# A vision tower on one core: the pointwise product three steps behind the first convolution, and three kinds of copies issued from one queue

## The chip, the cores and the metric

The kernel runs on one core of one Trainium2 chip. The time is device microseconds of one launch, the median of three runs: 2635.43 us (2634.55 to 2638.87). All data are 32-bit floats, or the reduced form fp32r that the tensor engine multiplies faster.

## The reference

64 images of 3 x 112 x 112 go through a convolutional stem, an attention layer and a mixture of four experts. The change touches the stem alone:

```
x = gelu(conv3x3(x, w0) * s0 + b0)                 # 12 channels, 112 x 112
# 7 x 7 regions of 16 x 16 pixels, each with its own weights:
y = gelu(depthwise3x3(region) * sdw + bdw)
x = gelu(pointwise1x1(y) * spw + bpw + region)     # the residual
x = gelu(conv4x4 stride 4 (x, w1))                 # 48 channels, 28 x 28
x = gelu(conv2x2 stride 2 (x, w2))                 # 48 channels, 14 x 14
tokens = conv2x2 stride 2 (x, w3)                  # 192 channels, 7 x 7 = 49 tokens
```

After it come attention (32 pairs of images) and the experts, which the change leaves as they are.

## The kernel before, in words

`conv_phase` works in 49 regions r = 7 gy + g, row gy of the grid and place g in it, all 64 images at once. Five engines run their own programs and meet at semaphores; the order on each engine is written out by hand as a loop over steps.

On the tensor engine a step holds the first convolution of region `step` (L633, L635: 27 matmuls), the depthwise convolution of region `step - 1` (L655: 72 small matmuls) and the pointwise product of region `step - 2` (L671: 56). At certain steps one more job stands in it: half of a grid row's strided 4 x 4 convolution (L695, after the pointwise product, at g = 6 for four regions and at g = 2 of the next row for three), the second convolution (L714, g = 3) and the third (L723, g = 4). Results go to two sets of three PSUM banks in turn (`bank_sets`), so a job waits until the job two before it has been read out.

The scalar engine follows in the same steps: `first_gelu` (L276) writes the activated region into G, which has two slots by parity; `depthwise_gelu` (L283) writes D, two slots; `last_gelu` (L294) comes after the residual sum; `strided_gelu` (L302) and `second_gelu` (L307) where those jobs are. The vector engine splits the next region's pixels into two fp32r parts (L508, L510), builds the depthwise and pointwise weight matrices (L527 to L558) and then adds bias and residual to the pointwise product (`add`, L568).

Two arrays change their layout by a copy from SBUF to SBUF. G goes to GQ (the residual; `move_residual`, L316, four DMAs of 192 KB, slot g + 1) and D to DQ (the input of the pointwise product, two slots; L237, four DMAs of 192 KB). The scalar engine issues the residual's copies, after the depthwise activations of its step. The sync engine issues the rows of x for the next grid row (`image_rows`, L208 to L214; one channel of one half of the images per step at g = 0 to 5: 224 KB and two of 14 KB), and after them the copies of D, which wait for `dw_act` (D written) and for `pw_mm` (the slot of DQ read). Each of these two engines has a queue of its own: q1 is the sync engine's, q10 the scalar engine's.

Semaphores that the prediction's steps touch: `c0_act`, `dw_act`, `c1_act` count activations, `pw_mm` and `c1_mm` matmul jobs, `pw_add` the residual sums, `gx` and `dq` the landed copies to GQ and DQ by parity, `x_split` the split regions.

Of the kernel before, what the change touches and what calls it, by code (L numbers as in the profile page):

```python
# [20 lines left out]
P = 128  # L21
IMAGES, CIN, SIDE = 64, 3, 112
GRID = 7
# [4 lines left out]
REGIONS = GRID * GRID  # L28
# [8 lines left out]
KS = KLO + KX  # L37
XW = SIDE + 2
GW = RS + 2
LAST_STEP = REGIONS + 1  # L40
NREG = HALF * RS
Q = RS // 4
SLOT = 64
# [2 lines left out]
GROUPS = ((0, 4), (4, 7))  # L46


def strided_at(step):

    found = [(gy, 0) for gy in range(GRID) if step == GRID * gy + 6]
    return found + [(gy, 1) for gy in range(GRID) if step == min(GRID * gy + 9, LAST_STEP)]


def bank_sets():

    order = []
    for step in range(LAST_STEP + 1):
        if step < REGIONS:
            order.append(("c0", step))  # L60
        if 1 <= step <= REGIONS:
            order.append(("dw", step - 1))
        if step >= 2:
            order.append(("pw", step - 2))
        order += [("c1", x) for x in strided_at(step)]
    return {job: 3 * (n % 2) for n, job in enumerate(order)}

# [5 lines left out]
def conv_phase(nc, a, XT, Y1, ident):  # L73

    x = a["x"]
    with ExitStack() as ctx:
# [12 lines left out]
        G = sb("G", [P, 2, HALF, 3, RS])  # L89
        GQ = sb("GQ", [P, GRID + 1, 3 * NREG])  # L90
        DQ = sb("DQ", [P, 2, 3 * NREG])
        D0 = sb("D0", [P, 3, NREG])

        D = (D0, space[:, 4480:6016].rearrange("p (t n) -> p t n", t=3))
# [61 lines left out]
        x_cleared = sem("x_cleared")  # L156
        x_loaded = sem("x_loaded")
        x_hi = sem("x_hi")
        x_split = sem("x_split")
# [6 lines left out]
        c0_act = sem("c0_act")  # L166
# [20 lines left out]
        def wait(eng, s, n):  # L187

            if n > 0:
                eng.wait_ge(s, n)  # L190
# [10 lines left out]
        @block.sync  # L201
        def _(sp):
            def image_rows(gy, h, c):
                first, last = gy == 0, gy == GRID - 1
                src = x[h * HALF:(h + 1) * HALF, c]
                p = KLO * h + c * HALO
                dst = X[:, gy % 2, :, 1:1 + SIDE]
                sp.dma_start(dst[p + 1:p + 1 + RS], src[:, RS * gy:RS * gy + RS, :].rearrange("b y x -> y b x")).then_inc(x_loaded, 16)  # L208

                if not first:  # L210
                    sp.dma_start(dst[p:p + 1], src[:, RS * gy - 1:RS * gy, :].rearrange("b y x -> y b x")).then_inc(x_loaded, 16)

                if not last:
                    sp.dma_start(dst[p + HALO - 1:p + HALO],  # L214
                                 src[:, RS * gy + RS:RS * gy + RS + 1, :].rearrange("b y x -> y b x")).then_inc(x_loaded, 16)
                else:
                    sp.dma_start(dst[p + HALO - 1:p + HALO],
                                 zrow[0:1, :].unsqueeze(1).broadcast_to([1, HALF, SIDE])).then_inc(x_loaded, 16)

            sp.wait_ge(x_cleared, 1)  # L220
            for h in range(2):
                for c in range(CIN):
                    image_rows(0, h, c)
            for step in range(REGIONS + 1):
                gy, g = step // GRID, step % GRID
                if step < REGIONS:
                    if gy < GRID - 1 and g < 6:
                        if g == 0:
                            sp.wait_ge(x_split, GRID * gy + 1)
                            sp.wait_ge(x_cleared, 2)  # L230
                        image_rows(gy + 1, g // CIN, g % CIN)
                if step >= 1:
                    r = step - 1
                    sp.wait_ge(dw_act, 3 * (r + 1))
                    wait(sp, pw_mm, 3 * (r - 1))
                    for q in range(4):
                        sp.dma_start(DQ[32 * q:32 * q + 32, r % 2, :],  # L237
                                     D[r % 2][q:P:4, :, :].rearrange("p t n -> p (t n)")).then_inc(dq[r % 2], 16)
            sp.wait_ge(dq[1], 64 * (REGIONS // 2))
            load_attention_weights(sp.dma_start, a, Y1, next_loaded)  # L240
            sp.wait_ge(next_loaded, 16 * 4)

        @block.scalar
        def _(act):
# [62 lines left out]
                    act.activation(H2[:, h, :, :], ps[:, 6 + h, 0:448].rearrange("p (b x) -> p b x", b=HALF),  # L307
                                   ACT.Gelu, bias=b2v[:, 0:1]).then_inc(c2_act, 1)

            def move_residual(r):  # L310
                gy, g = r // GRID, r % GRID
                act.wait_ge(c0_act, 3 * (r + 1))
                if gy and g < GRID - 1:
                    act.wait_ge(c1_mm, 2 * (gy - 1) + (1 if g + 1 < GROUPS[0][1] else 2))
                for q in range(4):
                    act.dma_start(GQ[32 * q:32 * q + 32, g + 1, :],  # L316
                                  G[q:P:4, r % 2, :, :, :].rearrange("p b t x -> p (b t x)")).then_inc(gx[r % 2], 16)

            for step in range(LAST_STEP + 1):
                if step < REGIONS:  # L320
                    first_gelu(step)
                if step >= 10 and step % GRID == 3:
                    second_gelu(step // GRID - 1)
                if 1 <= step <= REGIONS:
                    depthwise_gelu(step - 1)
                if step < REGIONS:
                    move_residual(step)
                if step >= 2:
                    last_gelu(step - 2)
                for gy, k in strided_at(step):  # L330
                    strided_gelu(gy, k)
            second_gelu(GRID - 1)
# [60 lines left out]
        def _(dve):  # L393
# [178 lines left out]
            for step in range(LAST_STEP + 1):  # L572
                if step + 1 < REGIONS:
                    split(step + 1)
                if step < REGIONS:
                    depthwise_matrices(step)
                if 1 <= step <= REGIONS:
                    pointwise_matrices(step - 1)
                if step >= 2:
                    add(step - 2)  # L580
                if step >= 11 and step % GRID == 4:
                    tokens(step // GRID - 1)
            tokens(GRID - 1)

# [1 line left out]
        def _(pe):  # L586
# [34 lines left out]
            def first_conv(r):  # L621
                base = BANKS["c0", r]
                pe.wait_ge(x_split, r + 1)
                if r < 3:
                    wait(pe, c0_act, 3 * r)
                if strided_at(r - 1):
                    pe.wait_ge(pw_add, 3 * (r - 2))
                else:
                    wait(pe, dw_act, 3 * (r - 1))
                taps = [(pw, px, kx) for kx in range(3) for pw, px in ((0, 0), (0, 1), (1, 0))]  # L630
                for n, (pw, px, kx) in enumerate(taps):
                    for h, rows in enumerate(XR):
                        mm(ps[:, base + h, :], W0[rows, pw, kx, :], XS[rows, r % 2, px, :, kx:kx + RS], start=(n == 0), stop=(n == 8))  # L633
                for n, (pw, px, kx) in enumerate(taps):
                    ins = mm(ps[:, base + 2, :], W0B[:, pw, kx, :], XS[:, r % 2, px, :, kx:kx + RS], start=(n == 0), stop=(n == 8))  # L635
                ins.then_inc(c0_mm, 1)

            def depthwise(r):
                base = BANKS["dw", r]
                pe.wait_ge(wd_ok, r + 1)  # L640
                pe.wait_ge(c0_act, 3 * (r + 1))
                if r == 1:
                    pe.wait_ge(dw_act, 3)
                for gy, k in strided_at(r):
                    pe.wait_ge(c1_act, 8 * gy + 4 * (k + 1))
                wait(pe, pw_add, 3 * (r - 1) if r == REGIONS - 1 or not strided_at(r) else 0)
                for kx in (1, 0, 2):
                    lo, hi = max(0, 1 - kx), min(RS, RS + 1 - kx)
                    for q in range(4):
# [8 lines left out]
            def pointwise(r):  # L658
                base = BANKS["pw", r]
                pe.wait_ge(wp_ok, r + 1)  # L660
                pe.wait_ge(c0_act, 3 * min(r + 3, REGIONS))
                if r == REGIONS - 2:
                    pe.wait_ge(c1_act, 8 * GRID - 4)
                if r == REGIONS - 1:
                    pe.wait_ge(dw_act, 3 * REGIONS)
                pe.wait_ge(dq[r % 2], 64 * (r // 2 + 1))

                def blocks(src, to, w, start, stop):
# [14 lines left out]
            def strided_conv(gy, k):  # L683
                lo, hi = GROUPS[k]
                wait(pe, c3_dve, 4 * gy)
                pe.wait_ge(dw_act, 3 * min(GRID * gy + (6, 9)[k], REGIONS))
                pe.wait_ge(g3, 3 * (gy * GRID + hi))

                def part(kx, rest, start, stop):
# [36 lines left out]

            for step in range(LAST_STEP + 1):
                if step < REGIONS:
                    first_conv(step)
                if step >= 10 and step % GRID == 3:  # L730
                    second_conv(step // GRID - 1)
                if step >= 11 and step % GRID == 4:
                    third_conv(step // GRID - 1)
                if 1 <= step <= REGIONS:
                    depthwise(step - 1)
                if step >= 2:
                    pointwise(step - 2)
                for gy, k in strided_at(step):
                    strided_conv(gy, k)
            second_conv(GRID - 1)  # L740
# [939 lines left out]
```

## Time and profile before

| | |
|---|---|
| median of three runs | 2635.43 us |
| profiled execution, and its span | 2636.61 us, 2634.9 us |
| tensor engine matmuls busy | 2355.2 us, 89% |
| vector / scalar engine busy | 1302.2 us / 1151.7 us, 49% / 44% |
| packets on q1, on q10, as a share of 16 DMA engines' span | 16.4%, 10.3% |
| issue to landing of one 192 KB copy, median | G to GQ 5.9 us, D to DQ 9.2 to 9.3 us |

The same profile in 40 slices of 65.9 us; the stem is the first 13 of them. Each digit is the busy share in tenths, PEclk the granted clock of the tensor engine:

```
PE   2898999898997874189999999999999999999998
DVE  5343343333431235455555555555555555555554
ACT  0355454544543220244544545445454444544444
PEclk9899999999998885599999999999999999999999
DMA  5888889987874000400000000000000000000000
```

The row DMA is the mean busy share of the 16 DMA engines: they work in the stem and hardly after it.

### The profile page before, as it was taken

Reading aid. Unit: us, or ns where it says so; the run is one execution under the profiler, and the core shown is the slowest. Engines: PE = TensorE matmul, PEld = TensorE weight load, DVE = VectorE, ACT = ScalarE, POOL = GpSimd, SP = SyncE. Lnnn points to the kernel's source line nnn. Section 1 sums busy time; section 2 is a strip of 40 time slices with the busy share of each in tenths; the row PEclk is TensorE's granted clock in tenths of the full one; section 3 lists DMA queues with packets and bytes.
Section 4 is the critical chain, followed back from the end, with each engine's and each line's share of the span. In section 5 each row is a group of like instructions: output and inputs, shape, how many; then the busy total and the mean of one; then the engine's idle time right before and its main releaser. Section 6 shows DMA issues by size and latency. Waiting matters only on the chain.

```text
span 2634.9 us, 54100 instructions
## 1 busy us (share of the span) xinstructions
PE 2355.2 (89%) x20387; PEld 1560.1 (59%) x20387; DVE 1302.2 (49%) x3188; ACT 1151.7 (44%) x1701; POOL 138.2 (5%) x241
## 2 busy tenths in 40 slices
PE   2898999898997874189999999999999999999998
PEld 1444444444553443167777777777777777777776
DVE  5343343333431235455555555555555555555554
ACT  0355454544543220244544545445454444544444
POOL 3000000000000000200000000000000000000000
PEclk9899999999998885599999999999999999999999
DMA  5888889987874000400000000000000000000000
GB/s 27 109 124 117 113 119 121 119 120 102 118 106 73 0 0 0 106 1 4 1 1 2 1 2 1 1 2 1 2 1 1 2 1 2 1 2 1 1 2 3
DMA packets 67605, 99.85 MB, mean 38 GB/s; under 512 B 45873, under 2 KB 53586, under 8 KB 67487
## 3 DMA queue, kind: packets, MB, share of 16 engines
q1 hardware_dynamic: 47256, 59.32, 16.4%
q10 hardware_dynamic: 20233, 38.86, 10.3%
q8 instruction: 88, 1.44, 0.3%
q14 instruction: 28, 0.23, 0.1%
HBM read 18.58 MB, written 2.41 MB: 8 GB/s over the span
## 4 chain that ended last, share of the span: by engine, by line
PE 48%; ACT 6%; issue 2%; DVE 1%; SPq 0%; DMA 0%; ACTq 0%; POOL 0%; POOLq 0%; DVEq 0%
PE psf L1429 12%; PE psf L1419 11%; PE psf L1462 9%; PE psf L1443 7%; PE psf L1454 3%; PE psf L1435 2%; ACT L1518 2%; ACT L1513 2%; ACT C L1510 1%; PE psf L1459 1%; PE psf L1468 1%; ACT HF L1518 1%; PE psf L1471 1%; DVE ZT L1614 1%; SPq L1329 0%
## 5 line engine op out<-in xcount | busy, mean ns | idle before, releaser
L1518 ACT ACTIVATE HF<-psf 128x768 f32<-128x768 f32 x512 | 387.1, 808 | 258.2 <-PE psf L1419 257.7
L1429 PE MATMUL psf<-HF,CT 128*64 128x384 f32 x2048 | 386.8, 499 | 0.6 <-DVE YT L1584 0.6
L1419 PE MATMUL psf<-R,FD 64*128 64x384 f32 x3072 | 339.1, 352 | 7.8 <-ACT HF L1518 7.8
L568 DVE SCALAR_TENSOR_TENSOR GQ<-ps,TQB,GQ 128x512 f32<-128x512 f32 x147 | 101.7, 746 | 468.4 <-PE ps L671 421.6
L1462 PE MATMUL psf<-FW,YT 128*128 128x384 f32 (+1 forms) x1280 | 291.8, 357 | 1.8 <-DVE LT L1600 1.8
L1443 PE MATMUL psf<-FW,ZT 128*128 128x192 f32 x1536 | 291.9, 325 | 0.7 <-DVE ZT L1614 0.7
L1462 PEld LDWEIGHTS psf<-FW,YT 128*128 128x128 f32 (+1 forms) x1280 | 211.1, 188 | 135.0 <-issue 133.0
L1419 PEld LDWEIGHTS psf<-R,FD 64*128 64x128 f32 x3072 | 256.7, 185 | 53.0 <-issue 37.1
L1443 PEld LDWEIGHTS psf<-FW,ZT 128*128 128x128 f32 x1536 | 259.0, 189 | 2.7 <-issue 1.8
L1611 DVE COPY ZS<-psf 128x384 f32<-128x384 f32 x256 | 142.7, 557 | 237.7 <-PE psf L1429 236.4
L1575 DVE TENSOR_TENSOR R<-psf,R 128x384 fp32r<-128x384 f32 x256 | 142.8, 558 | 235.8 <-ACT R L1504 235.8
L1504 ACT ACTIVATE R<-psf 128x384 fp32r<-128x384 f32 x256 | 125.8, 492 | 295.7 <-PE psf L1462 295.7
L671 PE MATMUL ps<-DQ,WP 32*32 32x512 f32 x2744 | 169.3, 691 | 72.5 <-DMA DQ<-Y 37.1
L294 ACT ACTIVATE GQ<-GQ 128x512 f32<-128x512 f32 x147 | 157.3, 1135 | 141.1 <-DVE GQ L568 141.1
L1429 PEld LDWEIGHTS psf<-HF,CT 128*64 128x64 f32 x2048 | 124.3, 136 | 156.5 <-issue 156.4
L1614 DVE COPY ZT<-psf 128x384 f32<-128x384 f32 x256 | 142.5, 557 | 56.3 <-PE psf L1435 37.7
L671 PEld LDWEIGHTS ps<-DQ,WP 32*32 32x32 f32 x2744 | 74.8, 112 | 147.9 <-issue 136.9
L655 PE MATMUL ps<-G,WD 32*32 32x480 f32 (+1 forms) x3528 | 153.6, 581 | 2.8 <-ACT Y L302 2.8
L276 ACT ACTIVATE G<-ps,b0v 128x512 f32<-128x512 f32 x147 | 90.4, 685 | 112.5 <-PE ps L635 112.5
L633 PE MATMUL ps<-XS,W 54*128 54x512 f32 x882 | 132.1, 443 | 7.8 <-ACT G L276 3.4
L633 PEld LDWEIGHTS ps<-XS,W 54*128 54x128 f32 x882 | 85.3, 197 | 75.0 <-issue 52.4
L635 PE MATMUL ps<-XS,W0B 118*128 118x512 f32 x441 | 128.5, 438 | 0.0
(251 smaller groups left out, 2648.8 us busy)
## 6 DMA issues: line engine op xcount, KB each, us to landing
GQ<-G ACTq DMA_DIRECT2D x196, 192.0 KB, 5.9
DQ<-D SPq DMA_DIRECT2D x100, 192.0 KB, 9.2
DQ<-Y SPq DMA_DIRECT2D x96, 192.0 KB, 9.3
X<-in_x SPq DMA_DIRECT2D x42, 224.0 KB
out_tokens<-fo SPq DMA_DIRECT2D x64, 36.8 KB
FW<-in_fw SPq DMA_DIRECT2D x1, 2304.0 KB, 15.2
X<-in_x SPq DMA_DIRECT2D x72, 14.0 KB
C<-in_fw SPq DMA_DIRECT2D x2, 384.0 KB
```

The source lines that it names most:

```text
L294: act.activation(dst, src, ACT.Gelu).then_inc(g3, 1)
L633: mm(ps[:, base + h, :], W0[rows, pw, kx, :], XS[rows, r % 2, px, :, kx:kx + RS], start=(n == 0), stop=(n == 8))
L655: ins = mm(out, WD[of, r % 2, t, kx, :], v, start=(kx == 1), stop=(kx == 2))
L671: ins = mm(ps[of:of + 32, base + to, :], WP[m, r % 2, w, :], DQ[m, r % 2, NREG * src:NREG * src + NREG], start=start, stop=stop)
L1419: ins = mm(ps[:, HB + 2 * c + img, 0:HH], D[IMG[img], e % 2, pd, P * c:P * c + P], R[IMG[img], e % 2, pr, cols], start=(n == 0), stop=(n = ...
L1429: ins = mm(ps[IMG[img], ZB, 0:HH], CT[:, i // 2 % 2, c, IMG[img]], HF[:, 2 * (i % 2) + c, img, :], start=(c == 0), stop=(c == 1))
L1443: ins = mm(ps[:, OB, 0:E], ZT[:, i % 2, x, :], W2[:, 3 * i + x, :], start=(i + x == 0), stop=(i == STAGES - 1 and x == 2))
L1462: ins = mm(b[:, 0:HH], YT[0:rows, s, py, :], W1[0:rows, pw, HH * i:HH * i + HH], start=(n == 0), stop=(n == 4))
L1518: act.activation(HF[:, 2 * (i % 2) + c, :, :], ps[:, HB + 2 * c:HB + 2 * c + 2, 0:HH], ACT.Gelu_apprx_tanh).then_inc(h_act, 1)
L1575: dve.tensor_tensor(R[:, e % 2, 1, cols], b[:, 0:HH], R[:, e % 2, 0, cols].bitcast(F32), ALU.subtract).then_inc(m_cp, 1)
L1611: dve.tensor_copy(ZS[:, i % 2, :], ps[:, ZB, 0:HH]).then_inc(z_cp, 1)
L1614: dve.tensor_copy(ZT[:, i % 2, :, :], b[:, 0:3 * P].rearrange("p (x n) -> p x n", n=P)).then_inc(m_cp, 1)
```

## The change

The pointwise product of a region runs one step later, with region `step - 3`, and everything tied to it (its matrices, the sum, the last activation, the strided, second and third convolutions) moves a step too; the loop has one step more. The scalar engine issues no copy any longer. The sync engine issues all three kinds: in a step the residual of region `step` as soon as `first_gelu` is done, then the rows of x, then D of region `step - 1`. At g = 0 and g = 3 from the second grid row on (`held`) the residual comes last in the step instead, since its slot of GQ is read by a strided convolution at the end of that step. The waits for PSUM banks follow the new order.

```diff
-LAST_STEP = REGIONS + 1
+LAST_STEP = REGIONS + 2
...
-    found = [(gy, 0) for gy in range(GRID) if step == GRID * gy + 6]
-    return found + [(gy, 1) for gy in range(GRID) if step == min(GRID * gy + 9, LAST_STEP)]
+    found = [(gy, 0) for gy in range(GRID) if step == GRID * gy + 7]
+    return found + [(gy, 1) for gy in range(GRID) if step == min(GRID * gy + 10, LAST_STEP)]
...
+            def move_residual(r):
+                gy, g = r // GRID, r % GRID
+                sp.wait_ge(c0_act, 3 * (r + 1))
+                if gy and g < GRID - 1:
+                    sp.wait_ge(c1_mm, 2 * (gy - 1) + (1 if g + 1 < GROUPS[0][1] else 2))
+                for q in range(4):
+                    sp.dma_start(GQ[32 * q:32 * q + 32, g + 1, :],
+                                 G[q:P:4, r % 2, :, :, :].rearrange("p b t x -> p (b t x)")).then_inc(gx[r % 2], 16)
+
+            def move_depthwise(r):
+                sp.wait_ge(dw_act, 3 * (r + 1))
+                wait(sp, pw_mm, 3 * (r - 1))
+                for q in range(4):
+                    sp.dma_start(DQ[32 * q:32 * q + 32, r % 2, :],
+                                 D[r % 2][q:P:4, :, :].rearrange("p t n -> p (t n)")).then_inc(dq[r % 2], 16)
+
             for step in range(REGIONS + 1):
                 gy, g = step // GRID, step % GRID
...
+                held = step >= GRID and g in (0, 3)
+                if step < REGIONS and not held:
+                    move_residual(step)
+                if gy < GRID - 1 and g < 6:
+                    if g == 0:
+                        sp.wait_ge(x_split, GRID * gy + 1)
+                        sp.wait_ge(x_cleared, 2)
+                    image_rows(gy + 1, g // CIN, g % CIN)
                 if step >= 1:
...
+                    move_depthwise(step - 1)
+                if step < REGIONS and held:
+                    move_residual(step)
...
-                if step < REGIONS:
-                    move_residual(step)
-                if step >= 2:
-                    last_gelu(step - 2)
+                if step >= 3:
+                    last_gelu(step - 3)
...
-                if 1 <= step <= REGIONS:
-                    pointwise_matrices(step - 1)
-                if step >= 2:
-                    add(step - 2)
+                if 2 <= step <= REGIONS + 1:
+                    pointwise_matrices(step - 2)
+                if step >= 3:
+                    add(step - 3)
...
             def first_conv(r):
...
-                if r < 3:
+                if r < 4:
                     wait(pe, c0_act, 3 * r)
-                if strided_at(r - 1):
-                    pe.wait_ge(pw_add, 3 * (r - 2))
+                elif strided_at(r - 1):
+                    pe.wait_ge(pw_add, 3 * (r - 3))
                 else:
-                    wait(pe, dw_act, 3 * (r - 1))
+                    pe.wait_ge(dw_act, 3 * (r - 1))
...
             def pointwise(r):
                 base = BANKS["pw", r]
                 pe.wait_ge(wp_ok, r + 1)
-                pe.wait_ge(c0_act, 3 * min(r + 3, REGIONS))
-                if r == REGIONS - 2:
+                if r < REGIONS - 3:
+                    pe.wait_ge(c0_act, 3 * (r + 4))
+                elif r < REGIONS - 1:
+                    pe.wait_ge(pw_add, 3 * r)
+                else:
                     pe.wait_ge(c1_act, 8 * GRID - 4)
...
                 if 1 <= step <= REGIONS:
                     depthwise(step - 1)
-                if step >= 2:
-                    pointwise(step - 2)
+                if step >= 3:
+                    pointwise(step - 3)
```

## Rows read from the trace of the kernel before

**Rows 1.** Waits, whole run: engine, line, releaser: us in total, times, longest.
```profile
PE ps L671 <- DMA DQ<-Y: 37.1, 16, 4.3
PE ps L671 <- DMA DQ<-D: 34.0, 14, 7.1
```

**Rows 2.** Windows: length; busy of PE, PEld, DVE, ACT, POOL; clock, DMA share, GB/s.
```profile
66.97:176.12 109.15, 95.36 (x1184) 53.12 (x1185) 39.30 (x138) 47.43 (x65) 0.00 (x0) 0.91 0.81 115
176.12:799.86 623.74, 563.47 (x7898) 294.19 (x7897) 236.40 (x786) 307.69 (x417) 0.00 (x0) 0.96 0.85 116
799.86:861.50 61.64, 44.30 (x647) 21.44 (x643) 11.88 (x35) 23.39 (x31) 0.00 (x0) 0.86 0.36 57
...
273.77:382.26 108.49, 99.38 (x1398) 51.37 (x1391) 41.14 (x137) 53.92 (x73) 0.00 (x0) 0.95 0.87 117
```

**Rows 3.** Timeline, PE, a step that waited for nothing: start, us, what.
```profile
483.13 7.51 PE L695 MATMUL ps<-GQ,W 32*64 32x512 f32 x128
490.57 2.57 PE L633 MATMUL ps<-XS,W 54*128 54x512 f32 x18
...
501.19 2.59 PE L633 MATMUL ps<-XS,W 54*128 54x512 f32 x18
```

**Rows 4.** Timeline, PE, the other jobs of a grid row.
```profile
312.91 5.80 PE L695 MATMUL ps<-GQ,W 32*64 32x384 f32 x128
...
323.68 3.38 PE L714 MATMUL ps<-Y,W 64*64 64x448 f32 x32
...
337.54 3.33 PE L723 MATMUL ps<-Y,W 128*96 128x224 f32 x16
```

**Rows 5.** Timeline, PE, pointwise products after a short and a long wait.
```profile
310.20 2.78 PE L671 MATMUL ps<-DQ,WP 32*32 32x512 f32 x56 [0.52 <-DMA DQ<-D]
```
```profile
405.12 5.34 PE L671 MATMUL ps<-DQ,WP 32*32 32x512 f32 x56 [4.11 <-DMA DQ<-D]
```

**Rows 6.** Timeline, the step before that wait: scalar engine, and both queues' issues.
```profile
387.38 1.85 ACT L276 ACTIVATE G<-ps,b0v 128x512 f32<-128x512 f32 x3 [2.53 <-PE ps L635]
...
390.48 1.12 ACTq L316 DMA_DIRECT2D GQ<-G  x2
...
392.28 2.48 SPq L237 DMA_DIRECT2D DQ<-D  x4
...
394.81 0.59 SPq L208 DMA_DIRECT2D X<-in_x  x1
```

**Rows 7.** DMA view, 398.7 to 401.5 us: packets, rate; the queue's share.
```profile
DMA packets 97, 0.40 MB, mean 143 GB/s; under 512 B 32, under 2 KB 32, under 8 KB 97
...
q1 hardware_dynamic: 95, 0.39, 101.4%
```

**Rows 8.** DMA view, 402.5 to 405 us, rows of x.
```profile
DMA packets 508, 0.30 MB, mean 119 GB/s; under 512 B 492, under 2 KB 492, under 8 KB 508
```

**Rows 9.** Timeline, DVE: the end of a split, and of the matrices after it.
```profile
411.19 0.45 DVE L508 CAST XS<-X 118x576 fp32r<-118x576 f32 x1
411.68 0.76 DVE L510 TENSOR_TENSOR XS<-X,XS 118x576 fp32r<-118x576 f32 x1
...
414.84 0.18 DVE L558 TENSOR_TENSOR WP<-TQ,mH 128x32 f32<-128x32 f32 x1
```

**Rows 10.** Timeline, the start: first rows of x issued, first G, the third region.
```profile
66.85 0.32 SPq L208 DMA_DIRECT2D X<-in_x  x1
...
75.68 1.85 ACT L276 ACTIVATE G<-ps,b0v 128x512 f32<-128x512 f32 x3
```
```profile
89.89 4.21 PE L633 MATMUL ps<-XS,W 54*128 54x512 f32 x18 [2.03 <-ACT D L283]
```

**Rows 11.** Timeline, PE, the end of the stem.
```profile
820.76 4.38 PE L655 MATMUL ps<-G,WD 32*32 32x512 f32 x72 [2.78 <-ACT Y L302]
...
834.80 5.34 PE L671 MATMUL ps<-DQ,WP 32*32 32x512 f32 x56 [7.09 <-DMA DQ<-D]
...
842.87 7.30 PE L695 MATMUL ps<-GQ,W 32*64 32x384 f32 x128 [2.73 <-ACT GQ L294]
```

More of the change, by code:

```diff
@@ L62, in bank_sets @@
             order.append(("dw", step - 1))
-        if step >= 2:
-            order.append(("pw", step - 2))
+        if step >= 3:
+            order.append(("pw", step - 3))
         order += [("c1", x) for x in strided_at(step)]
@@ L223, in _ @@
                     image_rows(0, h, c)
+            def move_residual(r):
[12 more added lines that the diff above has]
+                                 D[r % 2][q:P:4, :, :].rearrange("p t n -> p (t n)")).then_inc(dq[r % 2], 16)
             for step in range(REGIONS + 1):
                 gy, g = step // GRID, step % GRID
-                if step < REGIONS:
[L227 to L231, printed above, removed]
-                if step >= 1:
[L233 to L238, printed above, removed]
+                held = step >= GRID and g in (0, 3)
[6 more added lines that the diff above has]
+                    image_rows(gy + 1, g // CIN, g % CIN)
+                if step >= 1:
+                    move_depthwise(step - 1)
+                if step < REGIONS and held:
+                    move_residual(step)
             sp.wait_ge(dq[1], 64 * (REGIONS // 2))
@@ L308, in second_gelu @@
                                    ACT.Gelu, bias=b2v[:, 0:1]).then_inc(c2_act, 1)
[L310 to L317, printed above, removed]
             for step in range(LAST_STEP + 1):
@@ L321, in _ @@
                     first_gelu(step)
-                if step >= 10 and step % GRID == 3:
+                if step >= 11 and step % GRID == 4:
                     second_gelu(step // GRID - 1)
@@ L325, in _ @@
                     depthwise_gelu(step - 1)
-                if step < REGIONS:
-                    move_residual(step)
-                if step >= 2:
-                    last_gelu(step - 2)
+                if step >= 3:
+                    last_gelu(step - 3)
                 for gy, k in strided_at(step):
@@ L576, in _ @@
                     depthwise_matrices(step)
-                if 1 <= step <= REGIONS:
-                    pointwise_matrices(step - 1)
-                if step >= 2:
-                    add(step - 2)
-                if step >= 11 and step % GRID == 4:
+                if 2 <= step <= REGIONS + 1:
+                    pointwise_matrices(step - 2)
+                if step >= 3:
+                    add(step - 3)
+                if step >= 12 and step % GRID == 5:
                     tokens(step // GRID - 1)
@@ L641, in depthwise @@
                 pe.wait_ge(c0_act, 3 * (r + 1))
[L642 to L646, printed above, removed]
+                if r < 3 or r == REGIONS - 1:
+                    wait(pe, dw_act, 3 * r)
+                elif strided_at(r):
+                    for gy, k in strided_at(r):
+                        pe.wait_ge(c1_act, 8 * gy + 4 * (k + 1))
+                else:
+                    pe.wait_ge(pw_add, 3 * (r - 2))
                 for kx in (1, 0, 2):
@@ L660, in pointwise @@
                 pe.wait_ge(wp_ok, r + 1)
-                pe.wait_ge(c0_act, 3 * min(r + 3, REGIONS))
-                if r == REGIONS - 2:
+                if r < REGIONS - 3:
+                    pe.wait_ge(c0_act, 3 * (r + 4))
+                elif r < REGIONS - 1:
+                    pe.wait_ge(pw_add, 3 * r)
+                else:
                     pe.wait_ge(c1_act, 8 * GRID - 4)
-                if r == REGIONS - 1:
-                    pe.wait_ge(dw_act, 3 * REGIONS)
                 pe.wait_ge(dq[r % 2], 64 * (r // 2 + 1))
@@ L685, in strided_conv @@
                 wait(pe, c3_dve, 4 * gy)
-                pe.wait_ge(dw_act, 3 * min(GRID * gy + (6, 9)[k], REGIONS))
+                pe.wait_ge(dw_act, 3 * min(GRID * gy + (7, 10)[k], REGIONS))
                 pe.wait_ge(g3, 3 * (gy * GRID + hi))
@@ L729, in _ @@
                     first_conv(step)
-                if step >= 10 and step % GRID == 3:
+                if step >= 11 and step % GRID == 4:
                     second_conv(step // GRID - 1)
-                if step >= 11 and step % GRID == 4:
+                if step >= 12 and step % GRID == 5:
                     third_conv(step // GRID - 1)
@@ L735, in _ @@
                     depthwise(step - 1)
-                if step >= 2:
-                    pointwise(step - 2)
+                if step >= 3:
+                    pointwise(step - 3)
                 for gy, k in strided_at(step):
```

## Prediction, made before the changed kernel was run

> **What bounds the kernel now.** The stem is the only part that the change touches, so I first cut the span in windows [rows 2]: from the first convolution at 66.97 us to 861.50 us is the stem, 794.5 us; the 1773.4 us from there to the span's end stay as they are. In the stem the matmuls are busy for 88 to 92% of each window and the vector and scalar engines for at most half, so the tensor engine is first in line. The next view is the list of waits [rows 1]: the tensor engine's only large wait is the pointwise product (L671) waiting for the copy of D to DQ, 37.1 + 34.0 = 71.1 us over 30 times. The third view is the timeline, which says what a wait costs beyond itself. A pointwise product that waited 0.52 us takes 2.78 us; one that waited 4.11 us takes 5.34 us for the same 56 matmuls [rows 5]: its matmuls stream at the lower of the clock's two levels, 1.2 instead of 2.4 GHz, and the granted clock over a whole grid row is 0.95 instead of 1.00 [rows 2].
>
> So I work with a floor of the tensor engine. A step that waited for nothing takes 501.19 - 490.57 = 10.62 us [rows 3]. A grid row is seven of them and four more jobs, 7.51 us [rows 3] and 5.80, 3.38 and 3.33 us [rows 4]: 74.3 + 20.0 = 94.4 us. The trace has 108.5 us for it [rows 2]. The 14.1 us between are waits for DQ (71.1 us over the stem is near 10 us a row) and slow matmuls behind them.
>
> The second resource is the DMA engines. In that same row they are busy for a share of 0.87, which is 94.4 us of packets, and they move 117 GB/s x 108.5 us = 12.7 MB [rows 2]. While q1 alone is at work it gets 143 GB/s at a share of 1.01 [rows 7], rows of x 119 GB/s [rows 8]. At 143 GB/s the row's bytes take 89 us. Both engines' needs, 89 to 94 us and 94.4 us, are almost the same: the tensor engine can lose its waits, but the DMA engines will then have next to no idle time.
>
> **The change, part by part.** *The pointwise product a step later.* Before, D of region r is issued when its activation is done and the product stands one first convolution and one depthwise convolution later. In the rows, the residual is issued at 390.48 us, D at 392.28 us, and the product starts at 405.12 us, 12.8 us after the issue [rows 5, 6]. The two copies are 8 x 192 KB = 1.57 MB, 11.0 us at 143 GB/s, so some 1.3 us pass before the first packet and 1 to 2 us after the last. After the change a further step of 10.62 us or more stands between. I follow one plain step from its start at 0: first convolution to 5.0, G activated at 7.0 (1.85 us of scalar work [rows 6]), depthwise product to 8.1, D activated at 10.1, pointwise product to 10.6. D is issued then, since it waits for `pw_mm` of the product that has just run; its own product starts at 10.62 x 2 + 8 = 29.2. Behind it in the queue stand the residual (issued 7.0, packets 8.4 to 13.9) and a strip of x (2.1 to 2.4 us) in front, then D's own 5.5 us: it lands near 23.5. Margin 5.7 us where there was a wait of 4.
>
> *Over a grid row.* A plain step asks 11.0 + 2.1 = 13.1 us of the DMA engines in 10.6 us, so the queue falls behind in g = 1, 2 and catches up in the four steps with an additional job. Going through all seven (new lengths 18.1, 10.6, 10.6, 16.4, 14.0, 14.0, 10.6), with 5.5 us a copy and 2.4 us a strip, every copy of D lands 5 us or more before its product, G's slot is free 8 us before `first_gelu` needs it, and the row's last copy ends at 112.5, where the next held residual may begin at 113.6. The thinnest place is the sixth strip of x: it lands near 89.6, the split after it takes 1.2 us and all vector work up to the sum 3.8 us [rows 9], and the next row's first convolution wants the split at 93.7. It holds by 3 us.
>
> *Held residuals.* At g = 0 and 3 the residual starts 8 to 11 us later than an unheld one would. It is needed two steps on, 8 us after it lands; cost 0. If that cover went, it would be a wait of ACT's `first_gelu` and so of the next depthwise product.
>
> *Issues moved from ACT's queue to SP's.* SP issues 4 + 3 + 4 DMAs a step; four took 2.48 us and one 0.59 us [rows 6], so 6.7 us of 10.6. Behind a waiting SP instruction stand only other issues to the same queue. An issue that is slow because the queue is full has work in front of it, so it opens no hole. What can open one is SP standing at `c1_mm` (held) with nothing queued: 1 to 3 us a row of DMA idle, part of the count above. On ACT the issues lay beside activations; taking them away gains 0, with bounds of 0 and 2.4 us a step that nothing waits for, since ACT has 54 us of work in a row of 108 [rows 2].
>
> *Sum for the middle.* Window 176.12 to 799.86 is 40 steps, before and after with the same jobs: 40 x 10.62 + 5 x 7.51 + 6 x (5.80 + 3.38 + 3.33) = 537.4 us against 623.7, at most 86 us. Two resources each at 95% or more don't mesh without small waits. Bounds for that: 0 a row, and 6.6 us a row, if the DMA engines need their 94.4 us of packets and stand idle for 2.8 us before each of the two held residuals and 1 us more. I take 1.1 us a row, 6 us in all, nearest to the byte count at 143 GB/s, because the excess of the share over 1 (1.01 at full rate [rows 7]) shows that packets overlap and the 94.4 counts some time twice. Middle: -80 us.
>
> *Start* (66.97 to 176.12, 109.2 us). The third region's convolution no longer waits 2.03 us for D [rows 10]. Five plain steps come one after another with no additional job, so here the DMA queue does limit. It also starts later: the first strips of x were issued at 66.85 us and now stand behind the first residual, whose G is written at 77.5 [rows 10]. From 79 us on the queue has residual, strip (2.1 us here), residual, strip, D and so on with hardly a hole, 13.1 us a region, while the steps, from the fourth at 98.5 on, last 10.6 us. So D of regions 2 and 3 comes 2 to 3 us late each, the sixth strip lands near 149 and the first convolution of grid row 1, due at 146 and in need of the 1.2 us split, waits 5 us for it. Without waits the eighth step would end at 159 (98.5 + 4 x 10.6 + 18.1); with them at 168.5: -7.5 us. Bounds 0 and -17.
>
> *End* (799.86 to 861.50). The last pointwise product waits 7.09 us and then runs 2.56 us too long, the last strided half 1.50 us too long, and a depthwise product waits 2.78 us behind a strided half and runs 1.3 us too long [rows 11]: 15.2 us. In the new order 2.8 + 7.5 + 2.8 us of matmuls stand between the last D and its product, whose copy needs some 11 us with what is queued in front, and the depthwise product stands ahead of the strided half. About 1 us of wait stays, and the chain of the last sum, strided, second and third convolution and their activations is as it was. -11.5 us, bounds -5 and -15.
>
> Total -80 - 7.5 - 11.5 = -99 us on the profiled execution's 2636.6 us: 2537.6; the median of the runs lies 1.2 us below that execution, so 2536 to 2537.
>
> **Two rules of the Trainium skill.** The rate on which this rests is 143 GB/s with the engines' share at 1.01 [rows 7]. The Trainium skill, page "DMA: Bandwidth & Descriptors", section "Specifications", gives 435 GB/s as the ceiling of the path to SBUF. By that figure a row's 12.7 MB would be an estimated 29 us, the DMA engines would never bind, and the sum would be -6 us for the middle and -7 us for the start better, near 2524. The trace does not agree, and the measurement decides. In the traced step packets of both queues were under way together [rows 6], which bears on the second rule: the same page, section "Queues, rings and completion order", says that an engine takes packets from its waiting queues in turn. By that rule D used to advance beside the residual, and on one queue it must wait for all of it and for the strip; that is the 7.9 us which the walk through the step already has in it, and it makes the second rival below possible.
>
> **Rivals.** *The DMA engines become the bound.* For it: share 0.87 already [rows 2]. Against: the bytes at the full rate need 5 us less than the tensor engine. A row then takes 94.4 + 6.6 = 101 us, the middle gives (108.5 - 101) x 5.7 = 43 us, start and end 18: 2575. *The strips of x come late each row*, as at the start, since they now stand behind the residual: 5 us a row, x 5.7 = 28 us less gain, 2565. For it: only 3 us of margin. *The wait only moves*, to D's or G's two slots, which did not grow: `depthwise_gelu` of r needs D of r - 2 landed. For it: the slots are unchanged. Against: that landing is the one for which the product waits anyway, with 5 us of margin. 2635. *Slower: one queue does not carry what two did.* The same engines must serve residual, x and D in one order. For it: 119 GB/s where the rows of x run alone [rows 8], and no row shows the residual on q1. Against: 143 GB/s on q1 with D [rows 7]. It decides at 12.7 MB / 108.5 us = 117 GB/s; at 105 GB/s a row takes 121 us, +12.5 x 5.7 = 71 us, and 10 us more at the start: 2705 with the end's gain.
>
> **Chances and range.** Forecast 0.61, DMA bound 0.18, late strips 0.10, moved wait 0.05, one slow queue 0.06. The forecast's own range is 2522 (no allowance, and 9 us more at the start) to 2555. The range reaches up over the DMA-bound case and down to the floor: 2520 to 2582. About 0.2% (5 us) is what a measurement of this kernel can tell from no change: faster 0.89, the same 0.05, slower 0.06.
>
> **What would show it.** Right: L671's waits for DQ under 15 us in all; PE's granted clock 0.99 or more from the second grid row on; a grid row near 95.5 us with a DMA share near 0.97; the stem ending near 762 us. DMA-bound: waits for DQ stay at several us a row with a share at 1. Late strips: DVE's split (L508) waits for x once a row, and PE's first convolution behind it. Wrong altogether: a rate on q1 under 117 GB/s with the residual in it, or ACT waiting at L276 or L283 for a copy.

## The result, and the profile after

| | before | after |
|---|---|---|
| median, us | 2634.99 (2629.42 to 2638.87, 4 runs) | 2561.42 (2557.67 to 2565.02, 4 runs) |
| ratio of the two | | 0.9722, 95% interval 0.9699 to 0.9746 |
| span of the profiled execution, us | 2634.9 | 2561.4 |

The change takes off 73.6 us; 99 were forecast (2536 to 2537). The time lies in the range of 2520 to 2582, and 6 us above the forecast's own range of 2522 to 2555.

The waits of the tensor engine in the stem come first, as they did before [rows 1]. Columns as there.

```profile
PE ps L702 <- issue: 8.3, 5, 3.7
PE ps L678 <- issue: 7.8, 4, 4.9
PE ps L637 <- issue: 6.3, 2, 4.5
PE ps L702 <- ACT GQ L309: 4.2, 1, 4.2
...
PE ps L661 <- issue: 1.6, 1, 1.6
```

(Lines have moved: L637 and L639 are the first convolution, L661 the depthwise one, L678 the pointwise product, L702 the strided halves.) No wait for DQ is left of 71.1 us. In its place stand 24.0 us in which the engine waits for nothing that the profile shows, in the middle of groups of matmuls.

Windows of the changed kernel, cut at the same matmuls as [rows 2]: start, middle, end and four grid rows.

```profile
66.99:166.50 99.51, 88.14 (x1129) 50.32 (x1129) 41.97 (x147) 45.04 (x61) 0.00 (x0) 0.95 0.88 131
166.50:732.45 565.95, 548.46 (x7904) 315.22 (x7896) 229.70 (x762) 306.64 (x417) 0.00 (x0) 0.98 0.89 126
732.45:787.30 54.85, 45.49 (x700) 23.07 (x699) 16.48 (x49) 27.22 (x35) 0.15 (x1) 0.91 0.46 71
268.56:367.76 99.20, 96.35 (x1398) 55.37 (x1390) 41.24 (x137) 53.93 (x73) 0.00 (x0) 0.98 0.93 129
367.76:464.44 96.68, 95.14 (x1397) 54.23 (x1389) 41.34 (x137) 54.05 (x73) 0.00 (x0) 1.00 0.93 132
464.44:565.71 101.27, 96.11 (x1397) 54.43 (x1389) 41.34 (x137) 53.98 (x73) 0.00 (x0) 0.98 0.91 126
565.71:667.04 101.33, 97.51 (x1397) 56.92 (x1389) 41.23 (x137) 53.87 (x73) 0.00 (x0) 0.97 0.87 123
```

| part | before | after | gain | forecast |
|---|---|---|---|---|
| start, to the eighth step's end | 109.2 | 99.5 | 9.6 | 7.5 |
| middle, 40 steps | 623.7 | 566.0 | 57.8 | 80 |
| end, to the last matmul's result | 61.6 | 54.9 | 6.8 | 11.5 |

A grid row takes 96.7 to 101.3 us here (108.5 before, 95.5 forecast, 94.4 by the floor), and the share of time in which the DMA engines are busy is 0.87 to 0.93, so they have idle time in every row (the rows of the kernel before had 0.87 to 0.88). What remains to be explained are the 28.6 us by which the middle exceeds its floor of 537.4.

The timeline of the tensor engine shows one of the gaps. The strided half at g = 3 runs 99 of its 128 matmuls, stands still and goes on:

```profile
198.99 5.11 PE L702 MATMUL ps<-GQ,W 32*64 32x384 f32 x99
207.83 2.86 PE L702 MATMUL ps<-GQ,W 32*64 32x384 f32 x29 [3.74 <-issue]
```

A semaphore is waited for at the start of a half and in its middle, but not after 99 matmuls. The DMA view names what else arrives: packets of the kind `instruction`. Over the middle window (packets; for each queue its packets, MB and share of the engines' time):

```profile
DMA packets 33532, 71.56 MB, mean 126 GB/s; under 512 B 23216, under 2 KB 23216, under 8 KB 33455
...
q8 instruction: 62, 1.02, 1.1%
```

1.02 MB in 62 packets is 16 KB each, and 64 bytes for each of the 7904 + 7896 matmuls and weight loads that the window counts: from this match of counts q8 is taken to carry the tensor engine's own instructions, some 256 a packet. The same view for 200 to 204 us, just before the gap, and for 204 to 206.3 us:

```profile
DMA packets 560, 0.46 MB, mean 116 GB/s; under 512 B 519, under 2 KB 519, under 8 KB 560
...
q1 hardware_dynamic: 560, 0.46, 104.7%
```
```profile
q1 hardware_dynamic: 196, 0.32, 115.5%
q8 instruction: 1, 0.02, 5.3%
```

From 200 to 204 us only q1 moves anything, mostly rows of x; the instruction packet moves between 204.1 and 206.0, and matmuls start again at 207.83. The other seven gaps marked issue in the middle look the same: each ends 1.4 to 1.8 us after an instruction packet has landed. That is theory A: **the tensor engine runs out of instructions, because the packet that brings the next ones is late behind the copies.** Theory B was that a strided half (256 instructions in 6 us) uses them up too fast, whatever the DMA engines do.

### The profile page after: what moved, and what is told of

The parts are those of the page before. It is cut to its first block, busy times and chain, and to the rows that moved or that the text cites. A ratio compares the mean times of both kernels' runs of the same rounds, so it can differ in the third digit from the quotient of the medians.

```text
span 2561.4 us, 54097 instructions
## 1 busy us (share of the span) xinstructions
PE 2336.7 (91%) x20387; PEld 1582.6 (62%) x20387; DVE 1302.8 (51%) x3188; ACT 1152.2 (45%) x1701; POOL 138.2 (5%) x241
## 4 chain that ended last, share of the span: by engine, by line
PE 50%; ACT 6%; issue 2%; DVE 1%; SPq 0%; DMA 0%; ACTq 0%; POOL 0%; POOLq 0%; DVEq 0%
PE psf L1436 13%; PE psf L1426 11%; PE psf L1469 9%; PE psf L1450 7%; PE psf L1461 3%; PE psf L1442 2%; ACT L1525 2%; ACT L1520 2%; ACT C L1517 1%; PE psf L1466 1%; PE psf L1475 1%; ACT HF L1525 1%; PE psf L1478 1%; DVE ZT L1621 1%; SPq L1336 0%
## 5 line engine op out<-in xcount | busy, mean ns | idle before, releaser
L678 PE MATMUL ps<-DQ,WP 32*32 32x512 f32 x2744 | 158.3, 593 | 7.8 <-issue 7.8
L661 PE MATMUL ps<-G,WD 32*32 32x480 f32 (+1 forms) x3528 | 152.4, 576 | 1.6 <-issue 1.6
L637 PE MATMUL ps<-XS,W 54*128 54x512 f32 x882 | 134.1, 448 | 12.1 <-issue 6.3
L637 PEld LDWEIGHTS ps<-XS,W 54*128 54x128 f32 x882 | 86.7, 199 | 74.2 <-issue 51.4
L639 PE MATMUL ps<-XS,W0B 118*128 118x512 f32 x441 | 128.5, 438 | 0.0
L1442 PE MATMUL psf<-ident,ZS 128*128 128x128 f32 x768 | 125.7, 273 | 0.0
```

The lines of the kernel that those rows point to most:

```text
L661: ins = mm(out, WD[of, r % 2, t, kx, :], v, start=(kx == 1), stop=(kx == 2))
L678: ins = mm(ps[of:of + 32, base + to, :], WP[m, r % 2, w, :], DQ[m, r % 2, NREG * src:NREG * src + NREG], start=start, stop=stop)
L1442: ins = nc.tensor.transpose(b[:, P * x:P * x + P], ZS[:, i % 2, P * x:P * x + P], ident[:, :])
```

## The experiments

All times are medians; each ratio is to the kernel before on the same chip.

**One part alone: the third step of distance, the residual still on the scalar engine's queue.** In `move_residual` all `sp.` are `act.` again, called from the scalar engine's loop:

```diff
                 if 1 <= step <= REGIONS:
                     depthwise_gelu(step - 1)
+                if step < REGIONS and not held:
+                    move_residual(step)
                 if step >= 3:
                     last_gelu(step - 3)
+                if step < REGIONS and held:
+                    move_residual(step)
```

> The changed kernel, but the scalar engine issues the residual's copies again, after the depthwise activations (at the held steps after the last activation). If the third step of distance is the cause of the gain, this keeps nearly all of it: 2555 to 2575 us, with the tensor engine's waits for DQ gone. If the single queue carries part of it, it comes out 15 us or more above the changed kernel (2576 or more).

2586.86 us, ratio 0.9818 (0.9794 to 0.9843). The distance alone brings 1.8% of the 2.8%. The waits for DQ are gone (1.6 us left), but its middle, 585.3 us, has 25.9 us of waits marked issue.

**The other part alone: the queue, at the old distance.** `move_residual(step)` is called first in the sync engine's step of the kernel before.

> The kernel before, but the sync engine issues the residual as soon as the region is activated, then the rows of x, then D. If the distance is the cause, the product still waits for DQ about 1 to 4 us a step and more, since D now stands behind the rows of x: 2625 to 2665 us. If the queue is the cause, 2600 us or less.

2641.11 us, ratio 1.0032 (1.0017 to 1.0047): 0.3% slower. The waits for DQ are 78.8 us here, 71.1 before:

```profile
PE ps L670 <- DMA DQ<-D: 49.0, 13, 7.1
PE ps L670 <- DMA DQ<-Y: 29.8, 9, 5.7
```

The loss stands at the start: 118.8 us against 109.2; the middle takes 621.9 us against 623.7. So the queue is of use only together with the distance: parts of 45 us saved and 9 us lost give 74 us saved.

**Less load, the same tensor program.** Two kernels take different bytes away from the changed kernel: one the loads of x for grid rows 2 to 6 (the vector engine's wait for them goes too), one two thirds of each residual copy from the second grid row on. What is missing is computed from stale data; the tensor engine's work is the same.

```diff
-                if gy < GRID - 1 and g < 6:
+                if gy < 1 and g < 6:
```

> The changed kernel without the loads of x for grid rows 2 to 6 (those rows are computed from stale pixels; all other work stays): 12% fewer bytes on the DMA engines, the same instructions on the tensor engine. Theory A, the tensor engine stands still in the middle of a group of matmuls because a 16 KB packet of its own instructions is late behind the copies: the gaps marked issue fall to under 5 us in the middle of the stem, its grid rows take 94 to 96 us, total 2535 to 2548. Theory B, the instructions come late because the strided halves use them up fast, whatever the DMA engines do: the gaps stay at g = 3, total 2555 to 2565.

```diff
+                    w, b = (480, 10) if gy else (3 * NREG, HALF)
-                    sp.dma_start(GQ[32 * q:32 * q + 32, g + 1, :],
-                                 G[q:P:4, r % 2, :, :, :].rearrange("p b t x -> p (b t x)")).then_inc(gx[r % 2], 16)
+                    sp.dma_start(GQ[32 * q:32 * q + 32, g + 1, 0:w],
+                                 G[q:P:4, r % 2, 0:b, :, :].rearrange("p b t x -> p (b t x)")).then_inc(gx[r % 2], 16)
```

> The changed kernel, but from grid row 1 on each residual copy moves 10 of 32 images (the rest of the slot is stale): 30% fewer bytes, from SBUF to SBUF instead of from HBM, same tensor engine program. Theory A: gaps marked issue under 3 us in the middle, grid rows 94 to 95 us, total 2533 to 2545. Theory B: gaps stay, 2555 to 2565. If e3 removes the gaps and this one does not, it is reads of HBM or small packets that hold up the instructions, not the load as such.

2533.59 us, ratio 0.9616 (0.9593 to 0.9640), and 2534.14 us, 0.9612 (0.9589 to 0.9635). Their middle windows:

```profile
167.20:702.90 535.70, 534.29 (x7906) 311.67 (x7898) 228.93 (x762) 306.40 (x417) 0.00 (x0) 1.00 0.75 120
```
```profile
171.60:707.30 535.70, 534.29 (x7906) 311.75 (x7898) 228.95 (x762) 306.38 (x417) 0.00 (x0) 1.00 0.52 92
```

Both have 535.7 us, every grid row 94.0 or 94.1 us, no wait of the tensor engine at all in the window and a granted clock of 1.00. Theory A stands; B falls, since the same 15,800 instructions are used up as fast. The packet of the gap shown above can be followed in both. The strided half starts at almost the same time in e3_no_strips (198.99 in the changed kernel), and runs through:

```profile
199.11 5.80 PE L702 MATMUL ps<-GQ,W 32*64 32x384 f32 x128
```

Its instruction packet begins at 197.2 us there and at 204.1 us in the changed kernel, 6.9 us later; once begun it takes 1.5 and 1.9 us. The packet before it begins 2.1 us later (193.8 against 191.8). So the time is lost before the packet begins to move, and most of it at this one packet. The comparison also gives the account of the changed kernel's middle: 566.0 - 535.7 = 30.3 us are 16.0 us of gaps marked issue (8.1 + 6.1 + 1.8) and 548.46 - 534.29 = 14.2 us in which the same matmuls were busy longer; the granted clock of the window is 0.98 instead of 1.00, and the slow matmuls stand behind the gaps (a first convolution's 18 matmuls take 4.08 us behind the gap above and 2.59 us at full clock). Since e4_third_residual keeps all rows of x and has no gap, it isn't the small packets as such that hold the instructions up.

**Same bytes, moved away from the place of the gaps.** The gaps stand at g = 3, where the queue has fallen behind over the short steps.

```diff
+STRIPS = ((0, 1, 2), (), (), (3,), (4,), (5,), ())
...
-                if gy < GRID - 1 and g < 6:
+                if gy < GRID - 1:
...
-                    image_rows(gy + 1, g // CIN, g % CIN)
+                    for n in STRIPS[g]:
+                        image_rows(gy + 1, n // CIN, n % CIN)
```

> The changed kernel with the six strips of x per grid row moved off the short steps: three at g = 0, one each at g = 3, 4 and 5 (before: one each at g = 0 to 5). Same bytes. If the tensor engine's instructions are late where the copies have piled up (g = 3, after the short steps 1 and 2), there is 4 us less in front of them there: grid rows of 95 to 98 us instead of 96.7 to 102, total 2543 to 2555. If the load as such counts and not where it stands, it stays at 2557 to 2565.

2540.34 us, ratio 0.9639 (0.9618 to 0.9660): 21 us less than the changed kernel with every byte still moved. The gaps marked issue in the middle fall from 16.0 to 6.1 us, and that in the slowest of its five runs, which is the one profiled (2549.2; the others 2537 to 2543).

**The first strips ahead of the first residual**, `held = step == 0 or step >= GRID and g in (0, 3)`:

> As e5_placed, and at step 0 the strips go ahead of the first residual, into the 10 us in which the DMA engines have nothing to do. The start of the stem gains 3 to 6 us more against e5_placed: 2538 to 2551. If the start is held by something other than the queue, the same as e5_placed within 2 us.

2544.12 us, 0.9645 (0.9623 to 0.9668): no different. The start ends at 168.4 us against 168.9. It holds a gap marked issue of 5.1 us in both, so in the start too a gap of this kind counted, and the queue of strips did not.

**The residual early, but on the scalar engine's queue**, `move_residual` right behind `first_gelu`:

> As e1_lag_only (the scalar engine's queue carries the residual, 2587 us), but issued as early as in the changed kernel, right after the first activations. If the 25 us between e1_lag_only and the changed kernel come from issuing the residual some 3 us later, this one is near the changed kernel: 2558 to 2568. If they come from a second busy queue, in whose company the tensor engine's instructions wait longer, it stays at 2578 to 2592.

2569.11 us, 0.9752 (0.9728 to 0.9776). Of the 25 us between e1_lag_only and the changed kernel, 18 were the late issue. They came as gaps marked issue: 25.9 us of them in the middle of e1_lag_only, none in that of this kernel. Why a residual that is issued later makes them longer, no run shows. The other 8 us are at the edge of what the intervals can tell. The middle takes 565.5 us, as the changed kernel's 566.0, at the same DMA share of 0.89; but it is made up differently, with 25.5 us of waits for the scalar engine where the changed kernel has its gaps. The start is 6.0 us longer (to 172.5 us). The waits of the whole stem:

```profile
PE ps L637 <- ACT Y L284: 11.1, 9, 1.8
PE ps L637 <- ACT D L284: 10.8, 10, 1.9
PE ps L637 <- issue: 5.5, 1, 5.5
```

The timeline of one step says where the waits for D and Y come from. The scalar engine has to issue four DMAs before it may start the depthwise activations, and the next first convolution waits for their bank:

```profile
388.55 2.45 ACTq L317 DMA_DIRECT2D GQ<-G  x4
...
391.10 1.84 ACT L284 ACTIVATE D<-ps,TBD 128x512 f32<-128x512 f32 x3 [2.58 <-issue]
...
393.09 2.58 PE L637 MATMUL ps<-XS,W 54*128 54x512 f32 x18 [0.85 <-ACT D L284]
```

**Smaller packets, more issues** (on e5_placed): D in twelve DMAs of 64 KB, and the counts that are waited for raised with them.

```diff
                 for q in range(4):
-                    sp.dma_start(DQ[32 * q:32 * q + 32, r % 2, :],
-                                 D[r % 2][q:P:4, :, :].rearrange("p t n -> p (t n)")).then_inc(dq[r % 2], 16)
+                    for t in range(3):
+                        sp.dma_start(DQ[32 * q:32 * q + 32, r % 2, NREG * t:NREG * t + NREG],
+                                     D[r % 2][q:P:4, t, :]).then_inc(dq[r % 2], 16)
```

> As e5_placed, but each copy of D is issued as three DMAs of 64 KB with rows of 2 KB instead of one with rows of 6 KB: same bytes, smaller packets, 12 issues of about 0.6 us instead of 4. If the instructions' packet waits for whole packets in front of it, the gaps marked issue shrink further and it beats e5_placed by 2 to 6 us. If it waits for bytes or for the queue as a whole, no gain; if the sync engine's issue time (9.6 us of a 10.6 us step) binds, 5 to 30 us slower.

2542.43 us, 0.9648 (0.9624 to 0.9671). The middle is near its floor, with 0.9 us of gaps marked issue left and all bytes moved:

```profile
168.50:707.80 539.30, 535.50 (x7906) 308.85 (x7898) 229.15 (x762) 306.16 (x417) 0.00 (x0) 1.00 0.79 133
```

The total isn't better than e5_placed, because the start has a wait of 8.5 us for a late strip of x and the end one of 4.8 us for D. Three things had been changed at once, though: packets of 2 KB, DMAs of a third of the size, and issues that take 9.2 us where four take 2.5 (SP's timeline):

```profile
188.50 2.46 SPq L231 DMA_DIRECT2D GQ<-G  x4
191.06 9.21 SPq L239 DMA_DIRECT2D DQ<-D  x12
```

**Small packets without more issues.** DQ gets 64 bytes of padding between its parts, so that each row goes as three of 2 KB by the same four DMAs.

```diff
-        DQ = sb("DQ", [P, 2, 3 * NREG])
+        DQ = sb("DQ", [P, 2, 3, NREG + 16])
```

> The changed kernel with 64 bytes between the three parts of a row of DQ, so that a copy of D goes in rows of 2 KB with its four DMAs as before. e8_small_packets left no gap marked issue; two readings. P, an instruction packet waits for whole packets in front of it, so smaller ones let it pass: here too the gaps shrink (under 8 us in the middle of the stem), 2543 to 2554. Q, in e8_small_packets the sync engine's 12 issues (8 to 9 us) kept the queue short: here, with 4 issues, the gaps stay and it takes 2556 to 2566.

2557.68 us, 0.9697 (0.9680 to 0.9714), beside the changed kernel's 0.9722 (0.9699 to 0.9746): no difference that can be told. The packets did become smaller, 43,517 in the middle window for the same 71.56 MB (33,532 before), and the gaps stayed: 18.3 us.

```profile
DMA packets 43517, 71.56 MB, mean 126 GB/s; under 512 B 23216, under 2 KB 23216, under 8 KB 43440
```
```profile
PE ps L702 <- issue: 8.7, 4, 3.7
PE ps L678 <- issue: 6.9, 3, 5.3
PE ps L637 <- issue: 2.7, 1, 2.7
```

So the size of D's packets isn't the lever (the residual's stayed at 6 KB in both kernels). What is left is that D comes in twelve DMAs: that they are issued slowly, so that little stands in the queue, or that each is smaller. No run separates these two; slow issue, or pacing, is the reading that I went on with. The same padding on e6_placed_first:

> e6_placed_first with the padded DQ of e9_padded: meant as the version that beats all others. Reading P: middle of the stem at its floor of 537 to 541 us, start and end as in e6_placed_first: 2531 to 2539. Reading Q: as e6_placed_first, 2538 to 2546.

2542.69 us, 0.9647 (0.9632 to 0.9662), as e6_placed_first, with gaps marked issue of 5.3 us in the middle (6.5 there): the same answer.

**Pacing kept, start and end mended.** On e6_placed_first: twelve DMAs for D except for the last region; in the second kernel, whose edit is shown, also four through the first grid row.

```diff
+def pieces(r):
+
+    return 1 if r < GRID or r == REGIONS - 1 else 3
```

> e8_small_packets (D in 12 DMAs of 64 KB, which the sync engine takes 8 to 9 us to issue, so that little stands in the queue) with the strips ahead of the first residual at step 0 and the last copy of D in four DMAs. If pacing is what lets the instructions through, the middle of the stem is at its floor again (537 to 542 us), the start loses its 8.5 us wait for x and the end its 4.8 us wait for D: 2529 to 2537. If the start's loss was the sync engine's issue time and not the order, 2536 to 2542.

> As e11_paced, but D goes in four DMAs through the first grid row as well, where steps are short and the sync engine would need 11 us of issues in a step of 10.6. If issue time binds there, 3 to 6 us better than e11_paced; if instructions are late there without pacing (5.1 us in one gap in e6_placed_first), 3 to 6 us worse.

2541.54 us, 0.9642 (0.9626 to 0.9658), and 2537.88 us, 0.9639 (0.9622 to 0.9657). The middle of e12_paced_later is 537.6 us, at the floor:

```profile
167.50:705.10 537.60, 535.56 (x7906) 309.38 (x7898) 229.30 (x762) 306.22 (x417) 0.00 (x0) 1.00 0.78 132
```

Neither gains at the start what was expected: e11_paced waits 5.2 us for a strip of x there, e12_paced_later has a gap marked issue of 5.3 us instead. e12_paced_later has the lowest median of all with every byte moved, but e5_placed to e12_paced_later but for e7 and e9 lie within 2538 to 2544 us, and their intervals overlap: they beat the kernel before by 3.5 to 3.6% and the changed one by some 20 us, and among them these runs tell no order.

## Why the prediction was right or wrong

**What bounds the kernel** was right. The floor put together from rows (94.4 us a grid row, 537.4 us for the middle) is what two kernels with less DMA load reached to 0.4% (94.0 and 535.7). One reading under it was wrong: the matmuls are busy for 87% of the start and 72% of the end [rows 2], not for 88 to 92% of each window.

**The distance** was right: no copy of D is late, and no activation waits for a slot, so the moved wait did not come about. Of the signs named, the waits for DQ came true (0 us); the clock (0.97 to 1.00 a row), the grid row (96.7 to 101.3 us for 95.5), the DMA share (0.87 to 0.93 for 0.97) and the stem's end (787.3 us for 762) did not.

**The time lies in the range by some luck.** The range was drawn up to 2582 for a rival that did not happen; what took most of the 25 us over the forecast was in no term of the sum and no rival.

**The middle is where it failed**: "Two resources each at 95% or more don't mesh without small waits", for which I took 1.1 us a row, 6 us in all. It was 28.6 us over that floor, and the cause was not that copies and products mesh badly. I counted what the kernel's own queues move, and took the tensor engine's instructions as given. They come through the same DMA engines, 16 KB every 256 instructions, and with all copies under way some come late: 16.0 us of standing still and 14.2 us of slow matmuls after it. The trace of before had the hint: lines of kind `instruction` in the DMA view, and 3.1 us of waits marked issue in the middle (1.7 and 1.4), inside groups of matmuls. That its waits for DQ (55.8 us in the middle) gave the instructions time to come is likely, but not shown. It was not a lower load: the rows had a DMA share of 0.87 to 0.88 before. For it speaks e7_act_early, which waits 25.5 us for the scalar engine in its middle and has no gap marked issue at a share of 0.89.

**The DMA-bound rival** (2575, chance 0.18) is near in time and wrong in mechanism: no copy bound the kernel. That the share must come near 1 before the load costs anything was the error both in it and in my sentence on bounds; it cost 2.7 to 7.3 us a row at a share of 0.87 to 0.93.

**The late strips** came about in part: the vector engine's split waited five times for rows of x, 7.3 us at most, where it waited for none before. The tensor engine never waited for it in the middle, so it cost nothing there.

**The single queue.** It was taken as neutral at 143 GB/s. It carried the load, at 126 GB/s over the middle; the slower rival wanted a rate under 117 and fell. But the walk through the step credited it with nothing, while e1_lag_only and e7_act_early side by side show that the early residual it allows is worth 18 of 74 us, and e7_act_early alone that on ACT, in that early place, the issues are not free: the bounds "of 0 and 2.4 us a step that nothing waits for" hold only behind the activations, where they stood.

**Start**: 9.6 us for 7.5, for a partly wrong reason. The queue of strips was to cost 5 us and cost none there (the last strip landed before the split at 146.2 us, and its first convolution started at 148.4 without a wait; e6_placed_first gains nothing); gaps marked issue of 1.6, 4.5 and 1.7 us took its place. **End**: 6.8 us for 11.5. D isn't waited for, as forecast, but I let the clock recover. Instead the last strided half waits 1.5 us longer than before (2.73 us [rows 11]) and runs at the lower level again, and the second convolution with it:

```profile
766.12 8.07 PE L702 MATMUL ps<-GQ,W 32*64 32x384 f32 x128 [4.23 <-ACT GQ L309]
776.34 4.99 PE L721 MATMUL ps<-Y,W 64*64 64x448 f32 x32 [2.15 <-ACT Y L317]
```

Before they took 7.30 [rows 11] and 3.38 us: 0.8 and 1.6 us less.

## What to carry to other kernels

When a wait for copies is taken away, ask what else used the idle time of the DMA engines: an unrolled tensor program's own instructions came by them here, and the sign of their being late is a gap marked issue in the middle of a group of matmuls, with an `instruction` packet landing 1.4 to 1.8 us before its end. Then it is worth spreading the copies over the steps by how long each step is, or issuing them in more and smaller pieces, before trying to remove bytes. Take away load from a kernel once, leaving the compute as it is: it gives the floor in one run.

## What the runs showed of the hardware

Packets of instructions were late while the DMA engines' mean share over the row was 0.87 to 0.93; at 0.75 and 0.52, and at 0.78 and 0.79 with D in twelve DMAs, the middle had 0.9 us of such gaps or less. The share alone doesn't decide it: over their middles e1_lag_only has 0.88 and 25.9 us of gaps, the changed kernel 0.89 and 16.0, e5_placed 0.90 and 6.1, e7_act_early 0.89 and none. Making the packets of D three times smaller changed nothing (18.3 us of gaps against 16.0).

The Trainium skill, page "DMA: Bandwidth & Descriptors", section "Queues, rings and completion order", says that an engine serves its waiting queues in turn, a packet at a time, and that such a packet typically holds 9 to 17 descriptors. Which rows of this trace make up one such packet is not shown. If it were a single row of 6 KB, an instruction packet would wait an estimated 0.7 us at the 143 GB/s over 16 engines of [rows 7]; if it were seventeen of them, an estimated 12 us. In the gap shown above nothing of q8 moved in four microseconds of q1 traffic, which lies between, so the trace neither bears the rule out nor speaks against it. When that packet was asked for no trace shows either. What exactly delays it stays open: whether it queues behind writes already under way, or is asked for late.
